# Two-layer AdaLN network: weights and inputs laid out before the launch, expert slots side by side, the last stage's sums shared by GpSimd and VectorE

### What does this kernel compute?

```python
# mod = (silu(c) @ wmod) -> sa, ca, ga, sb, cb, gb ; |ga|, |gb| at least 0.25
h = layernorm(x) * (1 + ca) + sa
x = x + ga * L0_attn(h)        # 16 heads of 8: q, k = elu + 1; (q (k^T v)) / (q sum k), then w_proj
h = layernorm(x) * (1 + cb) + sb
x = x + gb * L0_ffn(h)         # norm * gamma + beta, 8 experts 128 -> 512 -> 128 (gelu), best two, weighted
...                            # the second layer, with its own c and wmod
x = x + ga * L1_attn(h)        # 8 heads of 16 with q, k biases; softmax over 512 keys; v of width 128, heads summed
h = layernorm(x) * (1 + cb) + sb
scores = h @ gate_w.T          # 8 experts
y = h + expert_w[argmax(scores)] @ h
x = x + gb * y
```

### What was edited?

The host hands over arrays in the layout that the kernel wants: x by pairs, c turned, the projections of the first layer turned, the q and k weights with their columns by head, all small columns in one array, each expert's first weights, bias and second weights in one row of each partition, the last experts turned. The steps on the chip that made these layouts are gone (`pw`, `pb`, the transposes of `dw`, the copies from DRAM to DRAM), and the once-only loads have another order. A token's row in the slot arrays is now computed so that the four slots of one partition in a group of four tiles lie side by side. In stage d the odd tiles of pairs 2 and 3 are summed on VectorE (`dy`) in a buffer of its own; the last pair's attention residual (`fil`) and the norm behind it (`en1`) are done mostly on VectorE; and the last pair's `ds` and its store come in two halves. The tables of lengths and urgencies that `arrange()` uses have other values, so the order of each engine's list changes too.

```diff
-W1ROW, W2ROW = F + FC, FC * D
+W2AT = F + FC
+ROW = W2AT + FC * D
+def on_pool(i, j):
+    return i < PAIRS - 2 or j % 2 == 0
+POOL_TILES = [(i, j) for i in range(PAIRS) for j in range(NT) if on_pool(i, j)]
+def halves(i):
+    return 2 if i == PAIRS - 1 else 1
...
         @block.sync
-            for l, k in enumerate(("L0_c", "L1_c")):
-                eng.dma_start(cT[:, l, :], io[k].rearrange("b d -> d b")).then_inc(ld["c"], 16)
             def load_x(pair):
-                for bb in range(2):
-                    eng.dma_start(X[QL * bb:QL * (bb + 1), NT * pair:NT * (pair + 1), :],
-                                  io["L0_attn_x"][2 * pair + bb].rearrange("(h q) d -> q h d", q=QL)).then_inc(ldx[pair], 16)
+                eng.dma_start(tiles(X, pair), io["x"][pair]).then_inc(ldx[pair], 16)
             load_x(0)
             for l, k in enumerate(("L0_wmod", "L1_wmod")):
                 eng.dma_start(wmod[:, l, :], io[k]).then_inc(ld["mod"], 16)
+            eng.dma_start(cols[:, :], io["cols"]).then_inc(ld["cols"], 16)
             for pair in range(1, PAIRS):
                 load_x(pair)
-            eng.dma_start(wgT[:, :], io["L0_ffn_Wg"].rearrange("e d -> d e")).then_inc(ld["wg"], 16)
-            for t, k in ((gam0, "L0_ffn_gamma"), (bet0, "L0_ffn_beta"), (gam1, "L1_attn_gamma"), (bet1, "L1_attn_beta")):
-                eng.dma_start(t[:, :], io[k].unsqueeze(1)).then_inc(ld["wg"], 16)
-            eng.dma_start(w1d[:, :, 0:F], io["L0_ffn_W1"]).then_inc(ld["wd"], 16)
-            for c in range(FC):
-                eng.dma_start(w2d[:, :, D * c:D * c + D], io["L0_ffn_W2"][:, P * c:P * c + P, :]).then_inc(ld["wd"], 16)
-                eng.dma_start(w1d[:, :, F + c:F + c + 1], io["L0_ffn_b1"][:, P * c:P * c + P].unsqueeze(2))...
             eng.wait_ge(consts, 2)
+            for k in range(2):
+                eng.dma_start(xs[k].rearrange("(p t) d -> p (t d)", p=P).rearrange("p (h n) -> p h n", h=2),
+                              zero.unsqueeze(1).broadcast_to([P, 2, 4 * TG * D // 2])).then_inc(zx, 16)
+            eng.dma_start(stf[:, 4096:5120], io["L1_attn_bv"]...).then_inc(ld["v"], 16)
+            eng.dma_start(stf[:, 3072:4096], io["L1_attn_Wv"]).then_inc(ld["v"], 16)
+            eng.dma_start(wqkv1[:, 0:2, :], io["qk"]).then_inc(ld["w1"], 16)
             for t in range(NT):
                 eng.dma_start(b2_blocks[E * t:E * t + E, t, :], io["L0_ffn_b2"]).then_inc(ld["b2"], 16)
-            for k in range(2):
-                eng.dma_start(xs[k].rearrange("(t p) d -> p t d", p=P),
-                              zero.unsqueeze(1).broadcast_to([P, TILES, D])).then_inc(zx, 16)
-            eng.dma_start(gateT[:, :], io["L1_ffn_gate_w"].rearrange("e d -> d e")).then_inc(ld["wg"], 16)
-            for t, k in enumerate("qk"):
-                eng.dma_start(wqk_raw[:, t, :], io["L1_attn_W" + k]).then_inc(ld["w1"], 16)
-                eng.dma_start(bqk_raw[:, t:t + 1], io["L1_attn_b" + k].unsqueeze(1)).then_inc(ld["w1"], 16)
-            ... (v and bv loads)
-            eng.wait_ge(ld["wd"], 16 * (1 + 2 * FC))
             def tile_weights(n):
-                eng.dma_start(w1s[:, n % WR, :], w1d[bass.ds(e, 1)]...).then_inc(w1_in[n % WR], 16)
-                eng.dma_start(w2s[:, n % WR, :], w2d[bass.ds(e, 1)]...).then_inc(w2_in[n % WR], 16)
+                eng.dma_start(ws[:, n % WR, :], io["experts"][bass.ds(e, 1)]...).then_inc(w_in[n % WR], 16)
...
+        def slot_rows(buf, g, n):
+            return buf[4 * P * g:4 * P * (g + 1)].rearrange("(p t) d -> p t d", p=P)[:, 0:n]
                 if kind == "bxl":
-                    eng.dma_start(xg[:, q % 3, 0:hi - lo, :], xs[i % 2][P * lo:P * hi].rearrange("(t p) d -> p t d", p=P))
+                    eng.dma_start(xg[:, q % 3, 0:len(tiles_of(j)), :], slot_rows(xs[i % 2], j, len(tiles_of(j))))
                 if kind == "byo":
-                    eng.dma_start(yd[i % 2][P * lo:P * hi].rearrange("(t p) d -> p t d", p=P), ys[:, q % 2, 0:hi - lo, :])
+                    eng.dma_start(slot_rows(yd[i % 2], j, 4), ys[:, q % 2])
                 if kind == "dst":
                     for bb in range(2):
-                        eng.dma_start(out[2 * i + bb].rearrange("(h q) d -> q h d", q=QL),
+                        eng.dma_start(out[2 * i + bb].rearrange("(h q) d -> q h d", q=QL)[:, lo:hi], ...
...
         @block.gpsimd
-                if kind == "pb":
-                    p.wait_ge(ld["w1"], 64)
-                    for t in range(2):
-                        own.count(nc.gpsimd.tensor_copy(wqkv1[:, t, :].rearrange("p (i h) -> p h i", h=H1), ...
-                    nc.gpsimd.tensor_copy(identp.rearrange("p (i h) -> p h i", h=H1), ...).then_inc(s_wq, 1)
...
         @block.vector
                 if kind == "brk":
-                    nc.vector.tensor_copy(posi[i], posf).then_inc(b_pos, 1)
+                    own.link(nc.vector.tensor_copy(slot, posf))
+                    own.count(nc.vector.tensor_scalar(row, slot, P - 1, 2, ALU.bitwise_and, ALU.logical_shift_left))
+                    own.count(nc.vector.tensor_scalar(lane, slot, 7, 3, ALU.logical_shift_right, ALU.bitwise_and))
+                    own.link(nc.vector.tensor_scalar(slot, slot, 7 * 4 * P, None, ALU.bitwise_and))
+                    own.link(tt(row, row, lane, ALU.bitwise_or))
+                    tt(posi[i], row, slot, ALU.bitwise_or).then_inc(b_pos, 1)
+                    if kind == "fil":
+                        half_f, half_x = Fb[:, 4 * j:4 * j + 4, :], tiles(X, i)[:, 4 * j:4 * j + 4, :]
+                        own.link(tt(half_f, half_f, modrow(1, i, 2)[:, 0:4], ALU.mult))
+                        own.count(tt(half_x, half_x, half_f, ALU.add))
                 if kind == "dx":
-                    tt(prod[:, n % 3], ps..., ohd..., ALU.mult)
+                    y = prod[:, m % 3] if on_pool(i, j) else prod_v
+                    tt(y, ps..., ohd..., ALU.mult)
+                if kind == "dy":
+                    own.link(tt(y[:, 0:4], y[:, 0:4], y[:, 4:8], ALU.add))
+                    own.link(tt(y[:, 0:2], y[:, 0:2], y[:, 2:4], ALU.add))
+                    own.count(tt(accd[:, j, :], y[:, 0], y[:, 1], ALU.add))
                 if kind == "ds":
-                    own.link(tt(accd, accd, modrow(1, i, 5), ALU.mult))
-                    tt(xt, xt, accd, ALU.add).then_inc(d_x, 1)
+                    own.link(tt(y, y, modrow(1, i, 5)[:, lo:hi], ALU.mult))
+                    tt(xt, xt, y, ALU.add).then_inc(d_x, 1)
...
         @block.tensor
-                if kind == "pw":                      # the transposes of w_qkv and w_proj
-                if kind == "pb":
-                    pe.wait_ge(s_wq, 1)
-                    nc.tensor.matmul(ps[:, 0:2], identp, bqk_raw[:, :], start=True, stop=True).then_inc(s_bq, 1)
-                if kind == "dw":                      # the transposes of the last experts
```

More of the change, by code:

```diff
@@ L94, in plan, with summed_on_pool @@
     PE, ACT, DVE, POOL, SP = "PE", "ACT", "DVE", "POOL", "SP"
+    def summed_on_pool(tile, depth):
+        m = POOL_TILES.index(tile) - depth
+        return of(POOL, "dx", *POOL_TILES[m]) if m >= 0 else None
     START = {PE: 7.0, ACT: 7.0, DVE: 9.0, POOL: 9.0, SP: 20.0}
@@ L127, in plan @@
         op(ACT, "atr", i, 0, 2.0, of(PE, "atr", i), of(DVE, "pc"), ring(i, PE, "apr", i - 1), give=("atr", i, 0))
-        op(PE, "aq", i, 0, 1.8, of(ACT, "atr", i), of(ACT, "pw"), take="pair")
+        op(PE, "aq", i, 0, 1.8, of(ACT, "atr", i), take="pair")
         op(ACT, "aq", i, 0, 2.4, of(PE, "aq", i), ring(i, PE, "anm", i - 1, 1), ring(i, DVE, "apk", i - 1, 1), give=("aq", i, 0))
@@ L232, in plan @@
                     op(ACT, "pvo", gr, 0, .65, of(PE, "pv", gr, NC - 1), ring(gr % 4 == 0 and gr, PE, "fin", p - 1, 1))
+        fin = "fil" if p == PAIRS - 1 else "fin"
         for k in range(2):
[L234 to L237, removed]
+            op(PE, fin, p, k, 1.1, of(ACT, "pvo", 4 * p + 3), take="pair")
+            op(DVE, fin, p, k, 1.35 if fin == "fin" else 2.6, of(PE, fin, p, k), ring(p, POOL, "fin", p - 1),
+               of(DVE, "bcb", PAIRS - 1), give=(fin, p, k))
+        if fin == "fin":
+            op(POOL, "fin", p, 0, 4.9, of(DVE, "fin", p, 1))
         if p == 0:
             op(SP, "dl", 0, 0, .6, of(DVE, "bcb", PAIRS - 1))
-            op(PE, "dw", 0, 0, 1.1, of(SP, "dl", lag=6.0), take="pair")
-            op(DVE, "dw", 0, 0, 1.3, of(PE, "dw"), give=("dw", 0, 0))
+            op(DVE, "dw", 0, 0, 1.3, of(SP, "dl", lag=6.0))
         i = p
-        norm("dn1", i, of(POOL, "fin", i), ring(i, DVE, "dn2", i - 1))
-        op(DVE, "dn2", i, 0, 2.2, of(POOL, "dn1", i), ring(i, PE, "dtr", i - 1))
+        if i < PAIRS - 1:
+            norm("dn1", i, of(POOL, "fin", i), ring(i, DVE, "dn2", i - 1))
+        else:
+            own_norm("en1", 0, of(DVE, "fil", i, 1), of(DVE, "dn2", i - 1))
```

(134 more changed lines are left out.)

144 lines of the change are left out of this document (61 added, 83 removed).

### What did one profiled run look like?

How to read it: one execution, slowest core, us unless ns; L and a number is a source line. 1 busy time by engine, 2 the same in 40 slices (tenths; PEclk the granted TensorE clock), 3 DMA queues, 4 the chain that set the end, 5 groups by cost and what they waited for, 6 DMA issues and landing times. The chain is left out here.

```text
span 796.3 us, 11738 instructions
## 1 busy us (share of the span) xinstructions
PE 623.6 (78%) x3638; PEld 395.5 (50%) x3638; DVE 502.1 (63%) x1139; ACT 374.1 (47%) x850; POOL 350.8 (44%) x410
## 2 busy tenths in 40 slices
PE   4305765599979989986898989969896989996781
PEld 2205552499879979875764533213322233443240
DVE  4302879841646294353687968978684788576753
ACT  1400322176886657644367667636464657331000
POOL 4104315603646754757606243731311020967856
PEclk9855795799999999998799999979898999998796
DMA  9672005158878979989778525351515220010011
GB/s 193 147 175 72 0 2 166 60 158 261 271 249 247 286 241 280 299 266 264 245 221 183 93 83 102 76 82 43 83 49 117 39 47 3 3 27 12 15 27 26
DMA packets 96397, 103.80 MB, mean 130 GB/s; under 512 B 16992, under 2 KB 67616, under 8 KB 94800
## 3 DMA queue, kind: packets, MB, share of 16 engines
q1 hardware_dynamic: 90592, 93.54, 44.6%
q0 software_dynamic: 4096, 8.40, 3.4%
q10 hardware_dynamic: 1648, 1.12, 0.8%
HBM read 80.41 MB, written 25.84 MB: 133 GB/s over the span
## 5 line engine op out<-in xcount | busy, mean ns | idle before, releaser
L1228 DVE TENSOR_REDUCE mxs<-PS 128x2 f32<-128x1024 f32 x128 | 151.1, 1220 | 56.4 <-PE PS L1445 55.7
L937 ACT ACTIVATE bufa<-PS 128x512 f32<-128x512 f32 x256 | 134.4, 609 | 83.5 <-PE PS L1460 57.8
L887 ACT ACTIVATE bufb<-PS,bufb 128x128 f32<-128x128 f32 x368 | 103.8, 375 | 78.4 <-PE PS L1411 76.7
L1411 PE MATMUL PS<-bufb 128*128 128x128 f32 x736 | 102.7, 288 | 12.3 <-DMA bufb<-first_weights 9.9
L1411 PEld LDWEIGHTS PS<-bufb 128*128 128x128 f32 x736 | 95.1, 202 | 18.2 <-issue 13.7
L1420 PE MATMUL PS<-bufb 128*128 128x128 f32 x736 | 100.9, 282 | 3.8 <-ACT bufb L887 3.8
L1460 PE MATMUL PS<-stk 108*128 108x512 bf16 x256 | 86.6, 403 | 21.6 <-DMA stk<-mT 10.9
L1420 PEld LDWEIGHTS PS<-bufb 128*128 128x128 f32 x736 | 93.6, 198 | 8.3 <-ACT bufb L887 4.9
L759 POOL DMA_INDIRECT slots_in<-bufb x64 | 64.6, 1009 | 71.6 <-DVE bufb L1174 53.0
L770 POOL DMA_INDIRECT bufb<-slots_out,bufb x64 | 62.1, 971 | 55.5 <-issue 49.9
L1445 PE MATMUL PS<-stk 96*128 96x512 bf16 x256 | 77.5, 395 | 7.1 <-DVE mxs L1228 5.9
(11 more groups left out here) (248 smaller groups left out, 971.5 us busy)
## 6 DMA issues: line engine op xcount, KB each, us to landing
bufb<-first_weights SPq DMA_DIRECT2D x92, 258.0 KB, 3.8
bufb<-second_weights SPq DMA_DIRECT2D x92, 256.0 KB
stk<-split SPq DMA_DIRECT2D x56, 128.0 KB, 7.7
split<-terms SPq DMA_DIRECT2D x8, 768.0 KB, 4.2
bufb<-slots_in SPq DMA_DIRECT2D x20, 256.0 KB, 4.2
slots_out<-bufb SPq DMA_DIRECT2D x20, 256.0 KB, 5.2
stk<-split SPq DMA_DIRECT2D x8, 384.0 KB, 4.9
slots_in<-stk SPq DMA_DIRECT2D x2, 1472.0 KB, 9.2
```

Source lines behind the costliest of these rows:

```text
L887: last = nc.scalar.activation(hs[:, n % HR, fc, :], ps[:, P * fc:P * fc + P], ACT.Gelu_apprx_tanh, bias=w1s[:, n % WR, F + fc:F + fc + 1])
L937: nc.scalar.activation(probs[:, i % PR, j, :], psum("s2", i, j), ACT.Exp, scale=DH1 ** -0.5)\
L1228: nc.vector.tensor_reduce(mxs[:, gr % 2, 2 * j:2 * j + 2, h], psum("s1", i, j).rearrange("p (c n) -> p c n", c=2), axis=AX.X, op=ALU.max)\
L1411: last = nc.tensor.matmul(ps[:, P * fc:P * fc + P], w1s[:, n % WR, P * fc:P * fc + P], xq[:, q % 2, P * x:P * x + P], start=True, stop=True)
```

### How long did it take before?

| quantity | value |
|---|---|
| median of three runs | 797.61 us (796.39 to 797.65) |
| profiled execution, its own time | 798.08 us |
| its span in the trace | 796.3 us |
| PE, DVE busy | 78%, 63% |
| ACT, POOL busy | 47%, 44% |
| DMA moved | 103.80 MB |

### Did it help?

The edit saved 6.4% of the run time.

The changed kernel took 744.23 us (median of four runs, 743.66 to 744.84) against 797.0 us for the kernel before in the same comparison (787.7 to 797.65). The ratio is 0.9363, 95% interval 0.9294 to 0.9433: 6.4% faster, some 51 to 53 us. The prediction said 749 us, in 738 to 762 us. The profiled execution of the changed kernel took 743.66 us, its span is 741.9 us.

What follows compares the result with a forecast made beforehand. It took two stretches, the start's wait for a late bias load and the end's GpSimd sums, as bounded by something other than useful work: 797.6 - 33 - 2 - 3 - 12 = 747.6, plus 1.4 for reordered queues: 749 us, range 738 to 762.

Steps and rivals of the forecast that it cites:

- The wait at the start: Start: removing the q/k weight reordering, which waits for the late bias load, from all three engines saves 33 us.
- The rest of the start: Start: turned projection weights and smaller transposing loads go too, allowed 2 us saved.
- The stage of the first experts: Expert stage: one weight load per tile, not two, and longer slot runs, against five added VectorE operations per pair; 3 us saved.
- Half of pair 3's sums on VectorE: End, pair 3: with half the tiles on VectorE, its products and sums take 15.2 us instead of 23.8; 8.6 saved.
- The last residual, norm, pair 2's sums and the split store: End: these add some 5 us saved; with pair 3's 8.6 and SBUF slowdown against them, 12 us net.
- I allow 1.4 for reordered queues: Whole kernel: the changed order of the queues costs 1.4 us, added to 747.6 to give 749 us.
- the large term: Start: the 33 us saved by removing the wait before the q/k weight reordering.

### Why was the prediction right, and which of its terms were not?

The main cause of the 51 to 53 us is the wait for late loads at the start. GpSimd could not reorder the second layer's q and k weights until the last of four small loads, issued from 58 us on, had landed; TensorE had a tiny product on them next in its fixed list, and every other engine then ran dry: from 31.4 to 64.4 us VectorE and ScalarE did nothing and TensorE 0.45 us of work. With those four loads alone issued 46 us earlier, and nothing else changed, the kernel before went from 795.74 to 759.61 us (ratio 0.957, interval 0.9503 to 0.9636), with all steps on the chip and all copies from DRAM to DRAM still in place. The removal of the work itself was not needed for this gain.

Point by point, with what the prediction put down for each:

- The wait at the start, 33 us. Right in mechanism and size: TensorE's next product of the first attention came 32.7 us earlier with only the loads moved (64.4 to 31.7 us), and 36.1 us came out at the end. Why 3 us more came out than the wait itself held isn't shown; the kernel before scatters over 8 us in those runs.
- The rest of the start, 2 us for the turned projection weights and the smaller loads. Too small: the same product comes at 27.3 us in the changed kernel against 31.7 with the loads moved alone, 4.4 us. Part of this can be the other order; no run separates them.
- The stage of the first experts, "3 us in all". Nearly nothing: from first to last expert product it takes 297.7 us before and 300.7 after. A comparison with equal tables of lengths and urgencies gives 2 us: 294.9 us in the kernel before with the loads moved alone, 292.9 in the changed kernel with the old tables. The number of DMA packets fell from 96397 to 41275 and the DMA share in this stretch from 0.82 to 0.78, but TensorE is busy for 269 to 273 us of it in both. That TensorE's work bounds the stretch, so that the lighter transfers gain nothing, fits this and was not tested by a run.
- Half of pair 3's sums on VectorE, "15.2 us instead of 23.8, so 8.6 saved". This step failed. From the first product to the last sum of pair 3 the changed kernel takes 20.45 us (716.02 to 736.47). VectorE became the bound: of the 19.20 us from GpSimd's first sum to the end it is busy 18.27. The estimate had 9.8 us of products and 5.4 us of sums, but the four sums took 8.0 us (1.85, 1.99 and 2.75 us beside GpSimd, 1.41 with GpSimd silent; not 1.35 each), and the first half of `ds`, the gating and the residual of the first four tiles, 2.3 us, had been left out though VectorE does it in between. Nor was all of the 23.8 us GpSimd's: its first sum started 3.8 us after the first product, for VectorE was still at pair 2's residual, and its eight sums took 20.1 us. With all sums back on GpSimd and the lists kept, that stretch takes 23.5 us and the kernel 746.29 us (743.38 to 751.54), 2.1 us more by medians (some 4 if each is measured against its own kernel before); with the lists arranged anew it took 744.47 us, no more than with the sums shared. For pair 2 the shared sums save 3.8 us between its first product and its last sum (18.0 against 21.8), but the next stretch, up to pair 3's first product, grows from 3.7 to 7.05 us: pair 3's turning and gate scores used to run beneath GpSimd's sums, and now stand behind VectorE's.
- The last residual, norm, pair 2's sums and the split store, "some 5", for a whole of 12 us net. With the whole last stage put back the changed kernel took 752.87 us (746.54 to 755.94), 8.6 us more, with a new order of the lists; with the residual and norm alone put back and the order kept, 747.42 us (745.62 to 751.82), 3.2 us more (some 6 against its own kernel before). So the stage gives some 8.6 us by medians, but the shared sums, the term that was to carry it, give only 2 to 4 with the order kept, and the residual and norm 3 to 6. The split store was not tried alone.
- "I allow 1.4 for reordered queues", as a cost. Wrong in sign: the changed kernel with the old tables of lengths and urgencies took 751.66 us (750.2 to 756.81), 7.4 us more. The order that the new tables give was worth more than either part of the last stage that was put back alone. The old tables were made for the old operations, so this is no price of an order as such.

So the sum of 749 came near 744.23 because the large term was right. That the rest came out near as well is in part luck: the last stage, put 3.4 us too high and on the wrong term, was outweighed by an order that gained 7.4 instead of costing 1.4. The three parts beyond the loads (8.6 for the last stage, 7.4 for the order, 4.4 at the start) add up to 20.4 us, while 15.4 us lie between the kernel with the loads moved and the changed one. They overlap, since a new plan gives a new order each time, or part of it is scatter; how much of each isn't settled.

The collisions of VectorE's sums with GpSimd's agree with what the Trainium skill says in "SBUF — State Buffer", section "Who interferes with whom": a VectorE instruction with two SBUF inputs contends with a GpSimd instruction that reads SBUF. Here the two-input sums show it (the same 128 x 256 step took 0.43 us with GpSimd silent, 0.83 and 1.37 beside it), and the products, which have one input in PSUM, were not slowed: 1.21 to 1.23 us for all 32 of them.

### What carries over to other kernels?

Where engines run fixed lists, look for the stretch in which all of them are idle, and follow it to the load it hangs on; if that load stands late in a queue that issues in order, moving it costs nothing and, as here, may be worth more than all that is done to the work. When work is taken from one engine and given to another, add up everything that the receiving engine does in that stretch, at the rate seen beside the other engine, for it may become the bound at once. And when lists come from a planner, compare with the lists held fixed as well: here the order alone moved the time by more than most of the changes under test.

### What did the runs show of the hardware?

How long the issue of a load holds SyncE differed by a factor of ten and more in the kernel before. The loads of the q and k biases took 0.43 and 0.45 us. One of the copies that gather columns of four bytes held SyncE for 8.26 us, while three others of the same shape took 2.33 to 2.82 us. The load of the first gate's weights, ahead of the copies from DRAM to DRAM, took 1.14 us; that of the last gate's, which has the same shape and stands behind them and behind the zero writes, 5.26 us (0.43 and 5.18 us where the four q and k loads were moved ahead of both). So the place in the queue counts and not only the load itself; what an issue waits for isn't shown. In this way a queue of some thirty issues, from 11.4 us on, reached to 62 us.

```profile
11.39 1.14 SPq L578 DMA_DIRECT2D wgT<-in_L_ffn_Wg_dram  x1
...
17.89 8.26 SPq L584 DMA_DIRECT2D first_weights<-in_L_ffn_b_dram  x1
...
52.87 5.26 SPq L592 DMA_DIRECT2D gateT<-in_L_ffn_gate_w_dram  x1
```

GpSimd's own sums grew too beside VectorE's: its 128 x 256 step from 0.73 to 1.06 us. And VectorE's last normalisation, eight operations with one input of 128 x 128 each, took 4.50 us beside GpSimd's sums in the changed kernel, and 2.14 us with GpSimd silent, in the run with the last residual and norm put back.

During the wait at the start the granted TensorE clock fell. It was 1.00 in the first 31 us, with TensorE busy for 15.31 of them, 0.51 over the 33 idle us (its lower level, 1.2 GHz), and 0.71 in the stretch behind, from 64.4 to 160.7 us. Without the wait it was no better: 0.70 from 27.3 to 123 us, with TensorE busy for 63.77 of 95.7 us. So no time came from a better clock there, and TensorE stands idle for a third of that stretch.

The windows of the kernel before at the start, with columns for the stretch, its length, the busy time of PE, PEld, DVE, ACT and POOL, the clock, the DMA share and GB/s:

```profile
0.00:31.00 31.00, 15.31 (x48) 9.45 (x48) 16.33 (x60) 11.17 (x19) 11.41 (x35) 1.00 0.91 190
31.40:64.40 33.00, 0.45 (x3) 0.48 (x3) 0.00 (x0) 0.00 (x0) 1.53 (x4) 0.51 0.65 157
```
